# Edge masks of the last stage with the chunks innermost, compared in bf16

### What does this kernel compute?

```python
xn = _layernorm(x, axis=-1)
x = x + _L1_gnn_ref(xn, edge_index, L1_gnn_W, L1_gnn_att_src, L1_gnn_att_dst, L1_gnn_bias) \
      + _L1_mix_ref(xn[None], ...)[0]
x = x + _L1_ffn_ref(_layernorm(x, axis=-1)[None], ...)[0]
```

### Which lines change?

The bf16 mask of a tile is laid out as node by chunk instead of chunk by node, so that the 18 chunks of one node are neighbours. The comparison takes the node numbers, written out once in that layout in bf16, and the edges' destinations, converted once to bf16 and repeated over the nodes. ScalarE reads the mask with its two free axes exchanged and still writes the float32 mask chunk by node; TensorE reads a chunk of it with a step of 18 elements, 36 bytes. The two conversions are done once at the start of the stage.

```diff
-        spread, spread_h, spread_t = sb("e_spread", [P, STEPS, P]), sb("e_spreadh", [P, 2, STEPS, P], BF16), sb("e_spreadt", [P, STEPS, P], BF16)
+        spread, spread_h, spread_t = sb("e_spread", [P, STEPS, P]), sb("e_spreadh", [P, 2, P, STEPS], BF16), sb("e_spreadt", [P, STEPS, P], BF16)
         ident_h = sb("e_identh", [P, P], BF16)
+        node_steps, dst_h = sb("e_nodesteps", [P, P, STEPS], BF16), sb("e_dsth", [P, T * STEPS], BF16)
...
                 act.wait_ge(s["spread_ready"], t + 1)
-                act.copy(spread[:, :, :], spread_h[:, t % 2, :, :]).then_inc(s["expanded"], 1)
+                act.copy(spread[:, :, :], spread_h[:, t % 2, :, :].rearrange("p n j -> p j n")).then_inc(s["expanded"], 1)
...
                     dve.wait_ge(s["expanded"], t - 1)
-                dve.tensor_tensor(spread_h[:, t % 2, :, :], g.node[:, :].unsqueeze(1).broadcast_to([P, STEPS, P]), wide(edges(g.e_dst, t), P), ALU.is_equal).then_inc(s["spread_ready"], 1)
+                dve.tensor_tensor(spread_h[:, t % 2, :, :], node_steps[:, :, :], edges(dst_h, t).unsqueeze(1).broadcast_to([P, P, STEPS]), ALU.is_equal).then_inc(s["spread_ready"], 1)
...
+            dve.tensor_copy(node_steps[:, :, :], g.node[:, :].unsqueeze(2).broadcast_to([P, P, STEPS]))
+            dve.tensor_copy(dst_h[:, :], g.e_dst[:, :])
             dve.memset(gate[:, :], -1.0)
...
                     for j in range(6):
-                        last = pe.transpose(st_ps[:, j * P:(j + 1) * P], spread_h[:, t % 2, r * 6 + j, :], ident_h[:, :])
+                        last = pe.transpose(st_ps[:, j * P:(j + 1) * P], spread_h[:, t % 2, :, r * 6 + j], ident_h[:, :])
...
                 for j in range(STEPS):
-                    last = pe.matmul(row_ps[:, j * 13:(j + 1) * 13], spread_h[:, t % 2, j, :], run_h[:, j, :], start=True, stop=True)
+                    last = pe.matmul(row_ps[:, j * 13:(j + 1) * 13], spread_h[:, t % 2, :, j], run_h[:, j, :], start=True, stop=True)
```

### What did one profiled run look like?

How to read it: one execution, slowest core, us unless ns; L and a number is a source line. 1 busy time by engine, 2 the same in 40 slices (tenths; PEclk the granted TensorE clock), 3 DMA queues, 4 the chain that set the end, 5 groups by cost and what they waited for, 6 DMA issues and landing times. The chain is left out here.

```text
span 4390.6 us, 62840 instructions
## 1 busy us (share of the span) xinstructions
PE 3282.5 (75%) x18617; PEld 2798.5 (64%) x18617; DVE 2713.6 (62%) x7767; ACT 1448.1 (33%) x3630; POOL 2228.7 (51%) x2408
## 2 busy tenths in 40 slices
PE   0297778788787876799945846777777777777877
PEld 0275666666666665688835835666666666666666
DVE  6354566566666655300057647887888887788775
ACT  0153111111111113233312334555555555555553
POOL 0002777777777750222244046666666656666660
PEclk9998999999998995999978967888888888878787
DMA  3102333333333321466634443333333333333330
GB/s 129 26 31 80 100 100 102 100 100 101 101 101 101 100 78 59 172 234 233 226 115 135 140 141 89 93 94 93 94 94 93 94 92 95 90 92 93 93 90 16
DMA packets 285954, 461.90 MB, mean 105 GB/s; under 512 B 51856, under 2 KB 207339, under 8 KB 285611
## 3 DMA queue, kind: packets, MB, share of 16 engines
q0 software_dynamic: 94752, 264.28, 21.7%
q1 hardware_dynamic: 190971, 194.83, 13.7%
HBM read 392.57 MB, written 72.78 MB: 106 GB/s over the span
## 5 line engine op out<-in xcount | busy, mean ns | idle before, releaser
L1762 POOL DMA_INDIRECT e_messages<-att_table,e_src x882 | 988.9, 1121 | 293.0 <-issue 293.0
L792 POOL DMA_INDIRECT b_messages<-sup_table,b_sources x882 | 855.1, 970 | 286.3 <-issue 227.0
L955 PE MATMUL b_agg<-b_messages,b_spread 128*128 128x256 f32 x1764 | 481.3, 441 | 191.8 <-DMA b_messages<-sup_table,b_sources 191.8
L955 PEld LDWEIGHTS b_agg<-b_messages,b_spread 128*128 128x128 f32 x1764 | 393.5, 226 | 279.7 <-issue 189.2
L2164 PE MATMUL e_aggps<-e_messages,e_spread 128*128 128x260 f32 x1764 | 403.2, 388 | 0.0
L2164 PEld LDWEIGHTS e_aggps<-e_messages,e_spread 128*128 128x128 f32 x1764 | 334.7, 192 | 49.6
L1273 POOL DMA_INDIRECT d_rows<-xe_table,slot_token x112 | 105.9, 945 | 408.9 <-PE d_turn L1313 259.1
L852 DVE TENSOR_SCALAR b_spread<-node,e_dst,e_weight 128x128 f32<-128x128 f32 x882 | 236.1, 357 | 104.3 <-PE b_agg L955 73.7
L1302 DVE TENSOR_TENSOR d_y<-d_down,d_w 128x512 f32<-128x512 f32 x56 | 38.8, 692 | 386.9 <-PE d_down L1334 386.9
L832 ACT COPY b_gathered<-b_agg 128x256 f32<-128x256 f32 x49 | 18.2, 372 | 723.9 <-PE b_agg L955 723.9
L1990 DVE TENSOR_TENSOR e_messages<-e_messages,e_ex 128x2304 f32<-128x2304 f32 x98 | 251.3, 2565 | 0.0
(11 more groups left out here) (440 smaller groups left out, 7543.7 us busy)
## 6 DMA issues: line engine op xcount, KB each, us to landing
d_w<-L_ffn_down SPq DMA_DIRECT2D x56, 640.0 KB, 4.9
d_w<-L_ffn_up SPq DMA_DIRECT2D x56, 514.0 KB, 3.8
conv<-c_conv SPq DMA_DIRECT2D x49, 384.0 KB, 2.8
e_conv<-conv SPq DMA_DIRECT2D x49, 384.0 KB, 3.6
y_table<-d_y SPq DMA_DIRECT2D x56, 256.0 KB, 2.1
b_messages<-sup_table,b_sources POOLq DMA_INDIRECT x882
e_messages<-att_table,e_src POOLq DMA_INDIRECT x882
att_table<-c_table SPq DMA_DIRECT2D x49, 134.0 KB, 2.0
```

The lines of the kernel that those rows point to most:

```text
L792: pool.indirect_dma_start(messages[:, b, j, :], None, g.sup_table[:, :], bass.IndirectOffsetOnAxis(ap=sources[:, b, j:j + 1], axis=0)).the ...
L955: last = pe.matmul(agg_ps[:, 0:D], spread[:, half, j % HALF, :], messages[:, b, j, :], start=j == 0, stop=j == STEPS - 1)
L1762: pool.indirect_dma_start(messages[:, t % 3, j, :], None, g.att_table[:, :], bass.IndirectOffsetOnAxis(ap=g.e_src[:, t * STEPS + j:t * STE ...
```

### How fast was the old version?

| | before |
|---|---|
| time, median of 3 runs | 4397.72 us (4394.53 to 4398.46) |
| profiled execution: its time, its span | 4392.37 us, 4390.6 us |
| granted TensorE clock, mean | 0.862 |
| VectorE busy | 2713.6 us (62%) |
| TensorE busy, matmuls | 3282.5 us (75%) |
| ScalarE busy | 1448.1 us (33%) |
| GpSimd busy | 2228.7 us (51%) |
| from 3000 to 4000 us: VectorE, TensorE, ScalarE, GpSimd busy | 802.9, 789.8, 527.4, 617.9 us |

### What did the forecast say?

A loop of waits through VectorE, ScalarE, GpSimd and TensorE sets the pace, the mask build beside it. Build and added copies 0, strided loads +0.6 us times 49, about 29 us: 4425 us, between 4385 and 4490 us.

### Did it help?

Change in run time: +2.1%.

| | before | after |
|---|---|---|
| time, median | 4397.16 us (4394.53 to 4398.46) | 4487.15 us (4486.78 to 4490.48) |
| ratio, 95% interval | | 1.021 (1.0196 to 1.0224) |
| span of the profiled execution | 4390.6 us | 4485.0 us |
| VectorE busy | 2713.6 us | 2651.7 us |
| ScalarE busy | 1448.1 us | 1552.4 us |

The kernel became 90 us slower, 1.84 us for each of the 49 tiles. The comparison did about halve; VectorE is busy 62 us less and yet the kernel is slower.

The account below looks back on a forecast made before the run.

Parts of the forecast that it names:

- the cast was taken as unchanged: ScalarE's widening cast, between the square and the rows the scan waits for: expected to stay at 2.10 us.
- a second microsecond on the cast: ScalarE's cast ahead of the scan: a second us there would cost nearly a us a tile, 50 us more.
- VectorE's 1.1 us of idle time ahead of norm: VectorE's wait in every tile for GpSimd's roots, behind the loop that sets the pace: 1.1 us.
- The strided weight loads: TensorE's mask loads, half as long again: pick +0.3 us, two groups behind norm +0.25 us each; +0.6 us a tile after slack.
- 0.2 us of slack: TensorE's pick had waited only 0.20 us for VectorE; subtracted from the cost of the strided loads.
- The comparison: VectorE's mask build: 2.55 us to about 1.3 us, the 1.25 us saved only lengthening idle time; worth 0 on the path.
- the loop of waits: From attend's last product through ScalarE's copies and square, GpSimd's roots, norm, TensorE's layers, pick and sums, back to VectorE.

### Why was the prediction wrong: the cast was taken as unchanged?

The direction, slower, was right; the forecast loss, 29 us, was a third of the 90 us measured.

**The main cause, which the prediction's sum had at zero.** The outcome comes from ScalarE's widening cast of the mask. Once it reads elements 36 bytes apart it takes 4.25 instead of 2.10 us for 2304 elements. With the cast's operands packed again and everything else of the change kept, the kernel took 4418.9 us against 4392.1 us before, a loss of 27 us instead of 90. With only the cast strided it took 4482.1 us, a loss of 90 us, as much as the whole change. The step that failed is the prediction's statement that the cast was expected unchanged. It gave no row for that. It put a price on the 36-byte step for the weight loads and none in its sum for the cast, though both read the same mask; a second microsecond on the cast stood beside the sum, as 50 us more, and the cast grew by 2.16 us.

The Trainium skill (Advanced Engine Details and Errata, Memory Cachelines) says that SBUF lines are 16 bytes and that an access pattern that takes a different line each time pays a penalty. The traces here agree: each element 36 bytes from the last took 1.85 ns (4253 ns / 2304), packed ones 0.91 ns (2095 / 2304); written 512 bytes apart they took 1.76 ns.

**How much of it reaches the end.** The prediction said that a second microsecond on the cast would cost nearly a microsecond a tile. That was right: measured with the loads packed, 2.17 us more of cast cost 90 us over 49 tiles, 1.84 us each. There was much less slack than VectorE's 1.1 us of idle time ahead of norm, where it waited for GpSimd's roots. The rows that follow the cast on ScalarE lead through the scan, a transpose on TensorE, and ScalarE's own next copies to the input of the layer, and that second route was about as long as the one through GpSimd's roots. Before the change the chain of waits took it in about seven of 28 tiles, after it in all 27 between 3000 and 4000 us. Its slack was TensorE's wait for VectorE ahead of pick (the matmuls that use the mask as weights), 7.8 us in 28 tiles or 0.28 us each, and that wait is gone in the changed kernel. By these rows 2.17 us less 0.28 us, 1.89 us a tile, is an estimate of the cost, near the 1.84 us measured.

**The strided weight loads.** The prediction took the stretches with these loads to grow by half: 0.3 us for pick, 0.25 us for each of two groups of six transposes of the mask, less 0.2 us of slack, which gave 0.6 us a tile and 29 us in all. Strided loads alone, with the cast packed, cost 27 us. That the total came out is in part luck, as two terms missed in opposite directions: pick's 18 loads with their matmuls doubled, 0.60 to 1.23 us, while all 18 transposes of a tile together took 2.06 us in place of 2.00 us with the loads strided. And beside the slow cast they cost next to nothing: with the loads packed again the kernel still took 4482.1 us, ratio 1.0203 (1.0186 to 1.0220) against 1.021 (1.0196 to 1.0224) for the whole change. Pick gained 0.63 us, and the 16 matmuls of the layer ahead of it grew from 2.73 to 3.25 us a tile, as the granted clock rose from 1.2 to 2.4 GHz later within them. What sets the moment of the rise stays open. It is not the strided loads alone: with them and a cast that wrote with the long step instead the 16 matmuls took 2.90 us, and with them and a packed cast 3.16 us.

**The comparison.** The prediction was right that VectorE's comparison, which builds the mask, would about halve (2.55 to 1.35 us) and be worth nothing. With all readers packed and the comparison at 1.35 us the kernel took 4390.3 us against 4392.1 us, ratio 0.9996 (0.9986 to 1.0005), and VectorE's idle time ahead of the scan grew from 1.6 to 2.8 us a tile. VectorE was 80% busy, but the loop of waits passed beside the build: as predicted, what the comparison saved came back as idle time. The layout was needed for the speed: with bf16 inputs in the old layout, one input at step 0, the comparison still took 2.55 us. The Trainium skill (VectorE: DVE Perf Modes, "Mode 2×_1P — pack two bf16 into one 32-bit read") asks for 16-bit types and a step of one element; the two durations agree with that.

### What carries over to other kernels?

A layout that makes one writer fast is paid by every reader: list them all, on every engine, and price each one's innermost step before counting the gain, above all where a reader sits on the loop of waits and the writer does not. Here 1.20 us were saved on an engine that then waited, and 2.16 us were added on one that was waited for. Idle time ahead of one instruction is slack for one route only; where two routes meet at the same engine, follow both before treating it as room. The costs of two slowed readers need not add up either, since TensorE's clock can give back or take away half a microsecond a tile between them, as it did here.

### What did the runs show of the hardware that was not expected?

- A ScalarE copy from bf16 to float32 of 128x2304 took 2.09 us packed, 4.25 us with the read 36 bytes apart and 4.05 us with the write 512 bytes apart: either side alone doubles it.
- bf16 weight loads whose columns are 36 bytes apart took about twice as long in a train with short matmuls: 18 with matmuls of 13 columns in 1.23 us against 0.60 us. With matmuls of 128 columns, 18 took 2.06 us against 2.00 us.
- Beside the slow cast, making those loads fast again changed the time by nothing that can be measured, since the matmuls just ahead ran longer at the lower clock (3.25 against 2.73 us a tile for 16).
